# Who loads the routed sums, who adds them and who stores the result at the end of a mixture-of-experts kernel

## The chip, the cores and the metric

The kernel runs on one core of a Trainium2 chip. The metric is the device time of one execution in microseconds (us); lower is better. TensorE (PE) does matrix products, VectorE (DVE), ScalarE (ACT) and GpSimd (POOL) work on tiles, SyncE (SP) only issues transfers (DMAs). DMAs can be issued by SP, ACT or POOL, and a core's transfers are carried out by its 16 DMA engines.

## The reference

One Flamingo-like layer on 2048 tokens of width 256: three rounds of slot attention with a GRU, whose result is added to x, then a mixture-of-experts block with one shared expert and seven routed ones (two per token):

```python
def _L0_ffn_ref(x, shared_up, shared_gate, shared_down, routed_up, routed_gate, routed_down, router_w):
    out = _swiglu(flat, shared_gate, shared_up, shared_down)
    ...
    for e in range(E_ROUTED):
        eo = _swiglu(flat, routed_gate[e], routed_up[e], routed_down[e])
        routed = routed + combine[:, e:e + 1] * eo
    return (out + routed).reshape(orig_shape)
x = x + jnp.tanh(g_xattn[0]) * _L0_xattn_ref(_layernorm(x, axis=-1), ctx_1024, ...)
x = x + jnp.tanh(g_ffn[0]) * _L0_ffn_ref(_layernorm(x, axis=-1), ...)
```

## The kernel before

Tokens stand in 16 tiles of 128 rows (`NT`), four tiles to a chunk (`NC` = 4 chunks c0 to c3 of `CW` = 512 rows, 512 KB each). The tiles of x after attention stay in SBUF: `x1a` holds chunks 0 and 1, `x1b` chunks 2 and 3 (`hand.x1_tiles`).

The expert part works through a list of units (`KINDS`). Seven units "A" (`HEAD`) run the shared expert over 256 tokens each. The routed units "B" and "S" follow; each loads its expert's weights and its gathered rows. One last unit "L" runs the shared expert over the last 256 tokens (tiles 14 and 15, the second half of chunk 3). It is number `END` in the list. Every unit's work is cut into steps: a gate product and an up product on TensorE, an activation on ACT, a product on DVE, a split into high and low parts on ACT and DVE, and the down product on TensorE three steps later (`LAG`). After the list each engine goes through the last steps and then through the code of the tail.

Shared results are added to `x1a`/`x1b` by DVE (`add_shared`, L1901, which reads the result from PSUM, where it is called `quad`). Routed results go another way: ACT scales them into `y_rows`, and POOL scatter-adds these into a DRAM array `g.sums` ("routed") by indirect DMAs (`add_rows`, L2200), each counted by the semaphore `added`.

The tail is what the change touches. When the last scatter-add has landed, SP loads the four chunks of `g.sums` into `routed_here` (L1691), one semaphore per chunk. DVE adds each chunk to `x1a`/`x1b` (`add_routed`, L1895, one instruction of 128x1024 per chunk, semaphore `res_done`), then adds the shared result of unit "L" (L1901, 128x512, semaphore `y_added`). SP stores chunk after chunk as they become ready (L1698), the last one in two halves, because only tiles 14 and 15 depend on L1901. No scheduler is involved: each engine runs its instructions in the order in which the code is written, and semaphores tie the engines together.

Of the kernel before, what the change touches and what calls it, by code (L numbers as in the profile page):

```python
# [8 lines left out]
ALU = mybir.AluOpType  # L9
# [3 lines left out]
P = 128  # L13
# [4 lines left out]
CW = 512  # L18
NC = S // CW
NT = S // P  # L20
TPC = CW // P
# [16 lines left out]
TPU = UW // P  # L38
# [4 lines left out]
TAIL = 1  # L43
# [1521 lines left out]
def experts(nc, a, out, g):  # L1565
# [69 lines left out]
    rest, over, first, jump, limit = (tiny(n, [P, 8]) for n in ("rest", "over", "first", "jump", "limit"))  # L1635
    above = tiny("above", [P, ROUTED, ROUTED])
    spare = tiny("spare", [P, 1])
    (max_done, exp_done, taken_done, rank_pe, consts, tri_one, placed, units_known,
     low_shares, high_shares) = g.semaphores(
        "max_done", "exp_done", "taken_done", "rank_pe", "consts", "tri_one", "placed", "units_known",  # L1640
        "low_shares", "high_shares")

    ranks = outs[:, 3, 0:(NT + 1) * ROUTED].rearrange("p (t e) -> p t e", e=ROUTED)
    total = ranks[:, NT, :]
    LOGITS = (3, 11, 13, 15)
    CONSTS = 8 + 2 * SLOT_UNITS + 3
    routed = g.place("routed_here", [P, NT, D], F32, g.e_at + 6 * CW * 4)
    routed_here = g.semaphores(*(f"routed_here{c}" for c in range(NC)))
    res_done, result_stored = g.semaphores("res_done", "result_stored")

    def wide(x):

# [9 lines left out]
    def tiles_up_to(u):  # L1662

        return sum(tiles_of(v) for v in range(HEAD, u))
# [7 lines left out]
    def sync(sp):  # L1672
        def load_rows(u):
            if u >= HEAD + 2:
                sp.wait_ge(meta_done, u - 1 - HEAD)
            if u == HEAD:
                sp.wait_ge(scattered, 16 * 2 * NT)
            sp.dma_start(x_rows[:, u % 2, 0:tiles_of(u)], rows(g.in_dram, u)).then_inc(x_loaded[u % 2], 16)

        sp.wait_ge(units_known, 1)  # L1680
        sp.wait_ge(up_pe, X_AT // UW * FT)
        for u in range(HEAD - 1, END):
            e = sp.value_load(g.expert_of[0:1, u + 1 - HEAD:u + 2 - HEAD], min_val=0, max_val=ROUTED)
            for i in range(PIECES):
                if i == (4 if u + 1 == HEAD else 0) and u + 1 < END:
                    load_rows(u + 1)
                weight_piece(nc, a, sp, "load", g, u + 1, i, e)

        sp.wait_ge(added, 16 * tiles_up_to(END))
        for c in range(NC):  # L1690
            sp.dma_start(routed[:, c * TPC:(c + 1) * TPC, :], g.sums[c * CW:(c + 1) * CW, :].rearrange(  # L1691
                "(t p) d -> p t d", p=P)).then_inc(routed_here[c], 16)
        for first, last in ((0, TPC), (TPC, 2 * TPC), (2 * TPC, 3 * TPC), (3 * TPC, NT - TPU), (NT - TPU, NT)):
            if last < NT:
                sp.wait_ge(res_done, -(-last // TPC))
            else:
                sp.wait_ge(y_added, HEAD + TAIL)
            sp.dma_start(out[first * P:last * P, :].rearrange("(t p) d -> p t d", p=P), hand.x1_tiles(first, last)  # L1698
                         ).then_inc(result_stored, 16)
        sp.wait_ge(result_stored, 16 * (NC + 1))  # L1700

    def tensor(pe):
        def x_transposes(u):
# [121 lines left out]
    def scalar(act):  # L1825
        def high(k):
            if k >= SPLITS:
                act.wait_ge(down_pe, k + 1 - SPLITS)
            if small(k):
                act.wait_ge(turned_pe, SMALLS.index(k) + 1)  # L1830
                src = hid_turned
            else:
                act.wait_ge(hid_done, k + 1)
                src = hid[:, k % HIDDEN]
            nc.scalar.activation(hid_hi[:, k % SPLITS], src, ACT.Copy).then_inc(hi_done, 1)

        def take_y_rows(u):

            act.wait_ge(down_pe, FIRST[u + 1])
            act.wait_ge(meta_done, u - HEAD + 1)  # L1840
            if u > HEAD:
                act.wait_ge(added, 16 * tiles_up_to(u))
            for i in range(tiles_of(u)):
                ins = nc.scalar.activation(y_rows[:, i, :], outs[:, u % 2, i * D:(i + 1) * D], ACT.Copy,  # L1844
                                           scale=share_of[:, u % 4, i:i + 1])
            ins.then_inc(y_rows_done, 1)

        def x_high(u):

            act.wait_ge(x_cols_pe, u + 1)  # L1850
            at, n = columns_at(u), tiles_of(u) * P
            nc.scalar.activation(x_hi[:, :, at:at + n], turned[:, :, 0:n], ACT.Copy).then_inc(x_hi_done, 1)

        def step(k):
            u, f = STEP[k]
            if k >= 2 and small(k - 2):
                high(k - 2)
            if k >= HIDDEN:
                act.wait_ge(hid_done, k + 1 - HIDDEN)
            act.wait_ge(gate_pe, k + 1)  # L1860
            nc.scalar.activation(act_g[:, k % HIDDEN], gates[:, k % 2, :], ACT.Silu).then_inc(act_done, 1)  # L1861
            if f == LAG and HEAD < u <= END:
                take_y_rows(u - 1)
            if u == HEAD and f == 5:
                act.wait_ge(y_added, HEAD)
                act.sem_inc(y_rows_done, HEAD)
            if k == 19:
                act.wait_ge(max_done, 1)
                nc.scalar.activation(flat(probs[:]), flat(probs[:]), ACT.Exp).then_inc(exp_done, 1)
            if k and not small(k - 1):  # L1870
                high(k - 1)
            if k in (9, 11, 13):
                hand.high_columns(act, (k - 7) // 2)
            if f == (2 if small(k) else 6) and HEAD <= u + 1 < END:
                x_high(u + 1)
            if piece_at(u, f):
                weight_piece(nc, a, act, "high", g, *piece_at(u, f))

        act.sem_inc(x_hi_done, HEAD)
        for k in range(len(STEP)):  # L1880
            step(k)
        high(len(STEP) - 1)

    def vector(dve):
        def low(k):
# [6 lines left out]
        def add_routed(c):  # L1892
            dve.wait_ge(routed_here[c], 16)
            tiles = hand.x1_tiles(c * TPC, (c + 1) * TPC)
            nc.vector.tensor_tensor(tiles, tiles, routed[:, c * TPC:(c + 1) * TPC, :], ALU.add).then_inc(res_done, 1)  # L1895
# [289 lines left out]
        for k in range(len(STEP)):  # L2185
            step(k)
        low(len(STEP) - 1)
        for c in range(NC):
            add_routed(c)
        dve.drain()  # L2190
        add_shared(END, HEAD)

    def gpsimd(pool):
        def add_rows(u):

            pool.wait_ge(y_rows_done, u + 1)
            if u > HEAD:
                pool.wait_ge(added, 16 * tiles_up_to(u))
            for i in range(tiles_of(u)):
                nc.gpsimd.indirect_dma_start(  # L2200
                    g.sums[:, :], bass.IndirectOffsetOnAxis(ap=target[:, u % 4, i:i + 1], axis=0), y_rows[:, i, :], None,
                    compute_op=ALU.add).then_inc(added, 16)

        def scatter(i):

            k, t = i // NT, i % NT
            nc.gpsimd.indirect_dma_start(
                g.in_dram[:, :], bass.IndirectOffsetOnAxis(ap=g.place_of[:, k, t:t + 1], axis=0),
                g.xn[:, t, :], None).then_inc(scattered, 16)

        for e in range(8):
            nc.gpsimd.memset(numbers[:, e:e + 1], float(e - 8)).then_inc(consts, 1)
        nc.gpsimd.iota(number[:], [[P, NT]], base=1, channel_multiplier=1, allow_small_or_imprecise_dtypes=True
                       ).then_inc(consts, 1)
        nc.gpsimd.iota(nobody[:], [[1, 1]], base=S + 1, channel_multiplier=1, allow_small_or_imprecise_dtypes=True
                       ).then_inc(consts, 1)
        for u in range(HEAD, END):
            n = KINDS[:u].count("S")
            for of, no in enumerate((-1, n) if KINDS[u] == "S" else (u - HEAD - n, -1)):
                nc.gpsimd.memset(unit_no[:, of, u - HEAD:u - HEAD + 1], float(no)).then_inc(consts, 1)  # L2220

        nc.gpsimd.memset(tri[:], 1.0).then_inc(tri_one, 1)
        pool.wait_ge(tri_one, 1)
        nc.gpsimd.affine_select(out=tri[:], in_=tri[:], compare_op=ALU.is_gt, fill=0.0,
                                base=0, pattern=[[1, P]], channel_multiplier=-1).then_inc(consts, 1)
        pool.wait_ge(g.cleared, 16 * 4)
        pool.wait_ge(placed, 1)
        pool.wait_ge(low_shares, 1)
        for i in range(NT):
            scatter(i)  # L2230
        pool.wait_ge(high_shares, 1)
        for i in range(NT, 2 * NT):
            scatter(i)
        for u in range(HEAD, END):
            add_rows(u)

    ex = g.experts = Store()
    ex.sync, ex.tensor, ex.scalar, ex.vector, ex.gpsimd = sync, tensor, scalar, vector, gpsimd
# [44 lines left out]
```

## Time and profile before

| | |
|---|---|
| median of 3 runs | 1224.51 us (1223.85 to 1225.7) |
| the profiled execution | 1222.69 us |
| its span, first to last instruction | 1220.6 us |
| PE / DVE / ACT / POOL busy | 97% / 72% / 56% / 20% of the span |

The profile is of one execution, with a span 2.1 us shorter than that execution's own time. Times in rows are us from the span's start, unless marked ns. A letter q after an engine (SPq, ACTq) means the engine's queue of DMA issues and control instructions.

### The profile page before, as it was taken

How to read it: one execution, taken by the hardware profiler on the slowest of the kernel's cores; microseconds unless marked ns; L12 is line 12 of the kernel's file. 1: busy time of each engine (PE TensorE's matmuls, PEld its weight loads, DVE VectorE, ACT ScalarE, POOL GpSimd, SP SyncE). 2: the span in 40 equal slices, each digit the busy share in tenths (PEclk: the TensorE clock that was granted, in tenths of full speed). 3: DMA queues.
4: the chain of work that ended last, by engine and by line, in shares of the span. 5: the costliest groups of instructions: out<-in, count | busy, mean ns of one | idle time of the engine just before them, and what ended most of it. 6: DMA issues, size and time to landing. Idle time of an engine off the chain costs nothing.

```text
span 1220.6 us, 19941 instructions
## 1 busy us (share of the span) xinstructions
PE 1186.6 (97%) x7253; PEld 1044.6 (86%) x7253; DVE 878.9 (72%) x1640; ACT 683.7 (56%) x1105; POOL 247.2 (20%) x244
## 2 busy tenths in 40 slices
PE   5999999999999999999999999999999999999996
PEld 3788778877887888778787889999999999999996
DVE  6587745766876576687776776646888888888884
ACT  5677633336665333476653233335777777777772
POOL 3431004410000252000014510063111212112121
PEclk9999999999999999999999999999999999999998
DMA  4200029100000100000113000045587888878854
GB/s 141 95 1 1 1 66 166 38 1 1 1 1 1 35 1 1 1 1 1 70 35 104 1 1 2 1 152 163 182 247 235 249 253 226 253 236 240 257 156 147
DMA packets 61998, 114.75 MB, mean 94 GB/s; under 512 B 5709, under 2 KB 39886, under 8 KB 61902
## 3 DMA queue, kind: packets, MB, share of 16 engines
q1 hardware_dynamic: 53758, 104.26, 28.5%
q0 software_dynamic: 7008, 9.21, 4.1%
q8 instruction: 58, 0.95, 0.3%
q14 instruction: 38, 0.31, 0.1%
q10 hardware_dynamic: 1136, 0.02, 0.1%
HBM read 95.02 MB, written 18.45 MB: 93 GB/s over the span
## 4 chain that ended last, share of the span: by engine, by line
PE 87%; DVE 4%; ACT 4%; issue 2%; DMA 2%; DVEq 1%; POOLq 0%; POOL 0%; SPq 0%; ACTq 0%
PE quad L108 27%; PE quad L109 27%; PE quad L110 27%; PE quad L851 1%; ACT E L978 1%; PE quad L868 1%; PE quad L1709 1%; DMA routed<-y_rows,target 1%; ACT E L984 1%; DVE ring_lo L1116 1%; ACT ring_hi L973 1%; DMA routed_here<-routed 1%; PE quad L859 1%; PE quad L1766 1%; PE quad L423 0%
## 5 line engine op out<-in xcount | busy, mean ns | idle before, releaser
L1861 ACT ACTIVATE act_g<-quad 128x256 f32<-128x256 f32 x216 | 83.0, 385 | 161.8 <-PE quad L110 161.3
L108 PE MATMUL quad<-h_hi,a_hi 128*128 128x256 f32 x480 | 137.3, 286 | 1.3 <-DVE hid L1931 1.3
L1931 DVE TENSOR_TENSOR hid<-act_g,quad 128x256 f32<-128x256 f32 x216 | 90.2, 418 | 65.3 <-PE quad L110 60.2
L109 PE MATMUL quad<-h_hi,a_lo 128*128 128x256 f32 x480 | 135.9, 283 | 0.0
L110 PE MATMUL quad<-h_lo,a_hi 128*128 128x256 f32 x480 | 135.7, 283 | 0.0
L108 PE MATMUL quad<-ring_hi,v_hi 128*128 128x512 f32 (+1 forms) x312 | 125.2, 401 | 4.0 <-DVE ring_lo L1116 3.0
L978 ACT ACTIVATE E<-E,neg_max,key_rstd 128x2048 f32<-128x2048 f32 (+1 forms) x39 | 81.9, 2100 | 78.6 <-DVE neg_max L1105 78.6
L2200 POOL DMA_INDIRECT routed<-y_rows,target x38 | 64.8, 1704 | 300.1 <-ACT y_rows L1844 295.3
L1116 DVE TENSOR_TENSOR ring_lo<-E,ring_hi 128x512 fp32r<-128x512 f32 (+1 forms) x156 | 108.9, 737 | 23.1 <-ACT ring_hi L973 22.6
L108 PE MATMUL quad<-h_hi,k_hi 128*128 128x512 f32 (+1 forms) x312 | 124.7, 400 | 0.7 <-DVE mx L1096 0.7
L109 PE MATMUL quad<-h_hi,k_lo 128*128 128x512 f32 (+1 forms) x312 | 123.2, 395 | 0.0
L109 PE MATMUL quad<-ring_hi,v_lo 128*128 128x512 f32 (+1 forms) x312 | 122.1, 391 | 0.0
L110 PE MATMUL quad<-h_lo,k_hi 128*128 128x512 f32 (+1 forms) x312 | 121.9, 391 | 0.0
L110 PE MATMUL quad<-ring_lo,v_hi 128*128 128x512 f32 (+1 forms) x312 | 121.8, 390 | 0.0
L1316 POOL TENSOR_TENSOR u_lo<-u_f,u_hi 128x512 fp32r<-128x512 f32 x24 | 38.0, 1604 | 397.9 <-ACT u_hi L989 397.9
L973 ACT ACTIVATE ring_hi<-E 128x512 fp32r<-128x512 f32 (+1 forms) x156 | 92.4, 625 | 42.6 <-PE quad L110 41.0
L1096 DVE CUSTOM_DVE_ANT_0 E<-quad,rstd_all 128x1024 f32<-128x1024 f32 (+1 forms) x78 | 94.5, 1222 | 26.5 <-PE quad L110 15.8
L1369 DVE TENSOR_TENSOR b_lo<-w_raw,b_hi 128x1024 fp32r<-128x1024 f32 x72 | 87.9, 1221 | 10.5 <-ACT b_hi L1366 10.5
L108 PEld LDWEIGHTS quad<-h_hi,a_hi 128*128 128x128 f32 x480 | 91.8, 191 | 1.6 <-DVE hid L1931 1.5
L109 PEld LDWEIGHTS quad<-h_hi,a_lo 128*128 128x128 f32 x480 | 91.9, 191 | 0.0
L110 PEld LDWEIGHTS quad<-h_lo,a_hi 128*128 128x128 f32 x480 | 91.8, 191 | 0.0
L1369 DVE TENSOR_TENSOR a_lo<-w_raw,a_hi 128x1024 fp32r<-128x1024 f32 x66 | 80.6, 1221 | 9.4 <-ACT a_hi L1366 8.4
(289 smaller groups left out, 3306.8 us busy)
## 6 DMA issues: line engine op xcount, KB each, us to landing
w_raw<-in_w SPq DMA_DIRECT2D x138, 512.0 KB, 4.8
expert_in<-zeros SPq DMA_DIRECT2D x2, 2451.0 KB, 29.4
ex_rows<-expert_in SPq DMA_DIRECT2D x16, 258.0 KB, 4.6
racc<-rinv SPq DMA_DIRECT2D x12, 256.0 KB, 3.9
a_raw<-in_w SPq DMA_DIRECT2D x6, 512.0 KB, 4.9
x_rows<-in_x SPq DMA_DIRECT2D x4, 512.0 KB, 7.9
routed<-zeros SPq DMA_DIRECT2D x2, 1024.0 KB, 19.9
routed_here<-routed SPq DMA_DIRECT2D x4, 512.0 KB, 5.5
```

Source lines behind the costliest of these rows:

```text
L108: nc.tensor.matmul(dst, w_hi, m_hi, start=start, stop=False)
L109: nc.tensor.matmul(dst, w_lo, m_hi, start=False, stop=False)
L110: return nc.tensor.matmul(dst, w_hi, m_lo, start=False, stop=stop)
L973: nc.scalar.activation(ring_hi[0:r, n % RING, :], piece(t, c, r), ACT.Copy).then_inc(hi_done, 1)
L978: nc.scalar.activation(tile_of(t, r), tile_of(t, r), ACT.Exp, bias=neg_max[0:r, p:p + 1], scale=g.key_rstd[0:r, t:t + 1], accum_out=zsum[0 ...
L1096: nc.vector.tensor_tensor_reduce(out=E[0:r, :, slot, :], in0=quad[0:r, 2 * h:2 * h + 2, :], in1=rstd_all[0:r, 2 * h * CW:(2 * h + 2) * CW] ...
L1116: nc.vector.tensor_tensor(ring_lo[0:r, n % RING, :], piece(t, c, r), ring_hi[0:r, n % RING, :].bitcast(F32), ALU.subtract).then_inc(lo_don ...
L1316: ins = nc.gpsimd.tensor_tensor(u_lo[c][:, e, :], u_f[c % 2][:, e, :], u_hi[c][:, e, :].bitcast(F32), ALU.subtract)
L1369: nc.vector.tensor_tensor(g.w_lo[w][m][:, cols], raw, g.w_hi[w][m][:, cols].bitcast(F32), ALU.subtract).then_inc(g.w_split[k], 1)
L1861: nc.scalar.activation(act_g[:, k % HIDDEN], gates[:, k % 2, :], ACT.Silu).then_inc(act_done, 1)
L1931: nc.vector.tensor_tensor(hid[:, k % HIDDEN], act_g[:, k % HIDDEN], gates[:, 2 + k % 2, :], ALU.mult).then_inc(hid_done, 1)
L2200: nc.gpsimd.indirect_dma_start(g.sums[:, :], bass.IndirectOffsetOnAxis(ap=target[:, u % 4, i:i + 1], axis=0), y_rows[:, i, :], None, compu ...
```

## The change

The tail's transfers are shared out: SP loads chunks 0 and 2 and later stores them; ACT, at the end of its program, loads chunks 1 and 3 and stores them. Every store is one of 512 KB; the last chunk is no longer stored in halves. Chunk 1 is added on POOL, in four instructions of 128x256 behind the last scatter-add, with a semaphore `res_pool` of its own. DVE adds chunk 0, then the shared result of unit "L", then chunks 2 and 3. A semaphore `tri_one` is merged into `consts`, with the wait for it at the same place.

```diff
-        sp.wait_ge(added, 16 * tiles_up_to(END))
-        for c in range(NC):
-            sp.dma_start(routed[:, c * TPC:(c + 1) * TPC, :], g.sums[c * CW:(c + 1) * CW, :].rearrange(
-                "(t p) d -> p t d", p=P)).then_inc(routed_here[c], 16)
-        for first, last in ((0, TPC), (TPC, 2 * TPC), (2 * TPC, 3 * TPC), (3 * TPC, NT - TPU), (NT - TPU, NT)):
-            if last < NT:
-                sp.wait_ge(res_done, -(-last // TPC))
-            else:
-                sp.wait_ge(y_added, HEAD + TAIL)
-            sp.dma_start(out[first * P:last * P, :].rearrange("(t p) d -> p t d", p=P), hand.x1_tiles(first, last)
-                         ).then_inc(result_stored, 16)
-        sp.wait_ge(result_stored, 16 * (NC + 1))
+        for c in (0, 2):
+            load_sums(sp, c)
+        for c in (0, 2):
+            store(sp, c)
+        sp.wait_ge(result_stored, 16 * NC)
+
+    def load_sums(eng, c):
+
+        eng.wait_ge(added, 16 * tiles_up_to(END))
+        eng.dma_start(routed[:, c * TPC:(c + 1) * TPC, :], g.sums[c * CW:(c + 1) * CW, :].rearrange(
+            "(t p) d -> p t d", p=P)).then_inc(routed_here[c], 16)
+
+    def store(eng, c):
+        if c == 1:
+            eng.wait_ge(res_pool, 1)
+        else:
+            eng.wait_ge(res_done, max(c, 1))
+        eng.dma_start(out[c * CW:(c + 1) * CW, :].rearrange("(t p) d -> p t d", p=P),
+                      hand.x1_tiles(c * TPC, (c + 1) * TPC)).then_inc(result_stored, 16)
...
         high(len(STEP) - 1)
+        for c in (1, 3):
+            load_sums(act, c)
+        for c in (1, 3):
+            store(act, c)
...
         low(len(STEP) - 1)
-        for c in range(NC):
-            add_routed(c)
+        add_routed(0)
+        add_shared(END, HEAD)
         dve.drain()
-        add_shared(END, HEAD)
+        add_routed(2)
+        add_routed(3)
...
         for u in range(HEAD, END):
             add_rows(u)
+        pool.wait_ge(y_added, HEAD)
+        pool.wait_ge(routed_here[1], 16)
+        for t in range(TPC, 2 * TPC):
+            tile = hand.x1_tiles(t, t + 1)
+            ins = nc.gpsimd.tensor_tensor(tile, tile, routed[:, t:t + 1, :], ALU.add)
+        ins.then_inc(res_pool, 1)
```

Since no other instruction moves, the order of each engine differs only at its end. SP's end before, with the semaphore that each row waits for (`x2` stands for two rows alike):

```order
383 L1691 DMA routed_here<-routed 128x4x256 [waits added]
384 L1691 DMA routed_here<-routed 128x4x256 x3
385 L1698 DMA out<-x1a 128x4x256 [waits res_done] x2
386 L1698 DMA out<-x1b 128x4x256 [waits res_done]
387 L1698 DMA out<-x1b 128x2x256 [waits res_done]
388 L1698 DMA out<-x1b 128x2x256 [waits y_added]
```

SP's end now:

```order
383 L1698 DMA routed_here<-routed 128x4x256 [waits added] x2
384 L1706 DMA out<-x1a 128x4x256 [waits res_done]
385 L1706 DMA out<-x1b 128x4x256 [waits res_done]
```

Of nine DMAs on SP four are left. The other four (the halves have become one) stand now at the end of ACT, behind its last split of `hid`:

```order
951 L1868 ACTIVATE act_g<-quad 128x256 [waits gate_pe,hid_done]
952 L1842 ACTIVATE hid_hi<-hid 128x256 [waits hid_done,down_pe] x2
953 L1698 DMA routed_here<-routed 128x4x256 [waits added] x2
954 L1706 DMA out<-x1a 128x4x256 [waits res_pool]
955 L1706 DMA out<-x1b 128x4x256 [waits res_done]
```

The store of chunk 3 (row 955) stands behind the store of chunk 1 (row 954), which waits for POOL. DVE's end before:

```order
1480 L1895 TENSOR_TENSOR x1a<-x1a,routed_here 128x1024 [waits routed_here0]
1481 L1895 TENSOR_TENSOR x1a<-x1a,routed_here 128x1024 [waits routed_here1]
1482 L1895 TENSOR_TENSOR x1b<-x1b,routed_here 128x1024 [waits routed_here2]
1483 L1895 TENSOR_TENSOR x1b<-x1b,routed_here 128x1024 [waits routed_here3]
1484 L1901 SCALAR_TENSOR_TENSOR x1b<-quad,tg_f,x1b 128x512 [waits down_pe]
```

And now:

```order
1480 L1906 TENSOR_TENSOR x1a<-x1a,routed_here 128x1024 [waits routed_here0]
1481 L1912 SCALAR_TENSOR_TENSOR x1b<-quad,tg_f,x1b 128x512 [waits down_pe]
1482 L1906 TENSOR_TENSOR x1b<-x1b,routed_here 128x1024 [waits routed_here2]
1483 L1906 TENSOR_TENSOR x1b<-x1b,routed_here 128x1024 [waits routed_here3]
```

The add of the shared result has moved from the end to the second place, and the add of chunk 1 has left DVE.

## Rows read from the trace of the kernel before

**Rows 1.** The page: span, and each engine's busy time and share

```profile
span 1220.6 us, 19941 instructions
PE 1186.6 (97%) x7253; PEld 1044.6 (86%) x7253; DVE 878.9 (72%) x1640; ACT 683.7 (56%) x1105; POOL 247.2 (20%) x244
```

**Rows 2.** The chain that ended last, from 1202 us: start, us, what

```profile
1202.44 4.03 DMA routed<-y_rows,target
...
1206.49 0.38 SPq L1691
...
1206.91 0.51 SPq L1691
...
1208.01 6.91 DMA routed_here<-routed
...
1214.94 1.22 DVE x1b L1895
...
1216.27 0.75 DVE x1b L1901
```

**Rows 3.** The tail in stretches: busy by engine, PE clock, DMA share, GB/s

```profile
1207.40:1207.60 0.20, 0.20 (x4) 0.20 (x3) 0.00 (x0) 0.05 (x1) 0.00 (x0) 1.00 0.15 51
...
1208.20:1208.40 0.20, 0.20 (x4) 0.20 (x3) 0.16 (x1) 0.04 (x1) 0.00 (x0) 1.00 0.29 20
...
1208.60:1208.80 0.20, 0.20 (x4) 0.20 (x4) 0.20 (x2) 0.05 (x1) 0.00 (x0) 1.00 0.83 236
...
1212.00:1213.00 1.00, 0.00 (x0) 0.00 (x0) 1.00 (x1) 0.00 (x0) 0.00 (x0) 1.00 1.09 346
...
1216.00:1217.00 1.00, 0.00 (x0) 0.00 (x0) 0.90 (x2) 0.00 (x0) 0.00 (x0) 0.50 1.10 391
...
1208.60:1219.60 11.00, 2.39 (x20) 2.18 (x19) 6.47 (x8) 0.42 (x1) 0.00 (x0) 0.73 1.08 369
...
1219.60:1219.80 0.20, 0.00 (x0) 0.00 (x0) 0.00 (x0) 0.00 (x0) 0.00 (x0) 0.50 0.67 231
```

**Rows 4.** SP's DMA issues of the tail, merged, in order of time

```profile
1206.49 2.03 SPq L1691 DMA_DIRECT2D routed_here<-routed  x4
1211.74 1.88 SPq L1698 DMA_DIRECT2D out<-x1a  x2
1214.74 2.68 SPq L1698 DMA_DIRECT2D out<-x1b  x3
```

**Rows 5.** Issue to landing: the loads of L1691, then L1698 from 1216.9 on

```profile
DMA to landing us min/median/max: 4.0/5.5/6.9
...
L1698 SPq DMA_DIRECT2D out<-x1b x1: 372/372/372, 1217.0 to 1217.0; - x1
...
DMA to landing us min/median/max: 3.1/3.1/3.1
```

**Rows 6.** VectorE's last instructions in order of time

```profile
1209.20 0.42 DVE L1889 TENSOR_TENSOR hid_lo<-hid,hid_hi 128x256 fp32r<-128x256 f32 x1 [0.21 <-ACT hid_hi L1835]
1210.48 1.22 DVE L1895 TENSOR_TENSOR x1a<-x1a,routed_here 128x1024 f32<-128x1024 f32 x1 [0.86 <-DMA routed_here<-routed]
1211.98 1.23 DVE L1895 TENSOR_TENSOR x1a<-x1a,routed_here 128x1024 f32<-128x1024 f32 x1 [0.27 <-DMA routed_here<-routed]
1213.49 1.23 DVE L1895 TENSOR_TENSOR x1b<-x1b,routed_here 128x1024 f32<-128x1024 f32 x1 [0.28 <-DMA routed_here<-routed]
```

**Rows 7.** ScalarE's last instruction, and when its queue got to the end

```profile
1208.75 0.42 ACT L1835 ACTIVATE hid_hi<-hid 128x256 fp32r<-128x256 f32 x1 [0.52 <-DVE hid L1931]
...
L201 ACTq DRAIN x1: 427/427/427, 1208.8 to 1208.8; - x1
```

**Rows 8.** GpSimd's two-input instructions of 128x256, early in the kernel

```profile
57.87 0.74 POOL L689 TENSOR_TENSOR v_lo<-ctx_rows,v_hi 128x256 fp32r<-128x256 f32 x1
...
69.98 2.72 POOL L689 TENSOR_TENSOR v_lo<-ctx_rows,v_hi 128x256 fp32r<-128x256 f32 x1
...
73.58 2.60 POOL L689 TENSOR_TENSOR v_lo<-ctx_rows,v_hi 128x256 fp32r<-128x256 f32 x3
```

**Rows 9.** VectorE beside the first two of these

```profile
57.22 1.22 DVE L1096 CUSTOM_DVE_ANT_0 E<-quad,rstd_all 128x1024 f32<-128x1024 f32 x1
...
69.81 2.29 DVE L1126 TENSOR_TENSOR racc<-racc,E 128x2048 f32<-128x2048 f32 x1
```

**Rows 10.** DMA queues of the page: packets, MB, share of 16 engines

```profile
q1 hardware_dynamic: 53758, 104.26, 28.5%
...
q10 hardware_dynamic: 1136, 0.02, 0.1%
```

More of the change, by code:

```diff
@@ L1637, in experts @@
     spare = tiny("spare", [P, 1])
-    (max_done, exp_done, taken_done, rank_pe, consts, tri_one, placed, units_known,
+    (max_done, exp_done, taken_done, rank_pe, consts, placed, units_known,
      low_shares, high_shares) = g.semaphores(
-        "max_done", "exp_done", "taken_done", "rank_pe", "consts", "tri_one", "placed", "units_known",
+        "max_done", "exp_done", "taken_done", "rank_pe", "consts", "placed", "units_known",
         "low_shares", "high_shares")
@@ L1645, in experts @@
     LOGITS = (3, 11, 13, 15)
-    CONSTS = 8 + 2 * SLOT_UNITS + 3
+    CONSTS = 8 + 2 * SLOT_UNITS + 4
     routed = g.place("routed_here", [P, NT, D], F32, g.e_at + 6 * CW * 4)
     routed_here = g.semaphores(*(f"routed_here{c}" for c in range(NC)))
-    res_done, result_stored = g.semaphores("res_done", "result_stored")
+    res_done, res_pool, result_stored = g.semaphores("res_done", "res_pool", "result_stored")
     def wide(x):
@@ L2220, in gpsimd @@
                 nc.gpsimd.memset(unit_no[:, of, u - HEAD:u - HEAD + 1], float(no)).then_inc(consts, 1)
-        nc.gpsimd.memset(tri[:], 1.0).then_inc(tri_one, 1)
-        pool.wait_ge(tri_one, 1)
+        nc.gpsimd.memset(tri[:], 1.0).then_inc(consts, 1)
+        pool.wait_ge(consts, CONSTS - 1)
         nc.gpsimd.affine_select(out=tri[:], in_=tri[:], compare_op=ALU.is_gt, fill=0.0,
```

## The prediction, made before the changed kernel ran

> **What bounds the kernel now.** The page comes first: TensorE is busy 97% of a span of 1220.6 us [rows 1], so almost the whole kernel is matrix products, which this change doesn't touch. What it touches is the stretch behind the last scatter-add. So the second view is the chain of waits, read from the end [rows 2]. The last scatter-add is issued at 1202.44 and lands 4.03 us later. SP issues the first load of the sums at 1206.49. The chain then hangs on the fourth load, issued at 1208.01 and landed after 6.91 us, at 1214.92. Then come the add of chunk 3 (1.22) and the shared add (0.75). The last store is issued at 1217.0 and lands 3.1 us later, at 1220.1 [rows 5]; the span ends 0.5 us after that. The tail is thus 1220.6 - 1206.49 = 14.1 us, and no change to it can touch the rest.
>
> The chain names adds and issues. The third view asks whether these or the transfers set the pace: the tail in short stretches [rows 3]. Packets begin about 1207.5, 1.0 us behind the first issue, but only trickle (20 GB/s around 1208.3). From 1208.6 on the DMA engines are full, at a share of about 1.09, and stay full until about 1219.7. The mean over 1208.6 to 1219.6 is 369 GB/s. That is all there is to move: four loads and four chunks of stores, 4.19 MB, at 369 GB/s 11.4 us, of which a little went ahead of 1208.6. Loads run at 346 GB/s, so a chunk of 524 KB takes 1.5 us; stores at 391, 1.35 us. VectorE confirms it: its adds start at 1210.48, 1211.98 and 1213.49, 1.5 us apart, and wait each time for the load [rows 6].
>
> So the DMA engines bound the tail. The adds on DVE keep pace with the loads, and each of SP's issues (2.03 us for four [rows 4]) lies behind transfers under way. A tail of 4.19 MB can't end sooner by moving adds or issues. It ends later if the engines run dry before the last store is issued.
>
> **The change, part by part.**
>
> *Loads.* SP issues chunk 0 at 1206.49 as before and chunk 2 at 1206.91, where chunk 1 was [rows 2]. ACT doesn't issue at 1206.5: its two loads stand behind its last split, and its queue gets to its end at 1208.8 [rows 7]. So chunk 1 goes out at 1208.8 (1.9 us later than now) and chunk 3 at about 1209.3 (1.3 us later than now, after an issue of 0.5, as on SP). This costs nothing in throughput, since chunks 0 and 2 keep the engines full until 1208.6 + 3.0 = 1211.6. It saves nothing either: the issue time that is shared out was covered.
>
> *Order of arrival.* ACT's transfers go through a queue of their own: the page has small ones of ACT in q10 beside SP's in q1 [rows 10]. Before, all eight went one behind the other. How two such queues share is not shown in this trace for large transfers. Bounds: in order of issue, chunk 1 lands at 1213.4 and chunk 3 at 1214.9; with half of the rate for each queue, ACT's half rate lasts from its start until SP's queue is empty. I take the half. ACT's packets start between 1209.8 and 1210.9 (1.0 to 2.1 us behind the issue, as at 1206.49); I take 1210.4. Then chunk 2 ends at 1212.8, chunk 1 at 1213.4. From there chunk 3 shares with the store of chunk 0 (issued 1211.7) and ends at about 1216.2. With 0.3 from last packet to landing (1214.6 to 1214.92 now), chunk 2 lands at 1213.1, chunk 1 at 1213.7, chunk 3 at 1216.5, 1.6 us later than now.
>
> The Trainium skill's page "DMA: Bandwidth & Descriptors" (Issuing engines are not separate DMA queues) states that transfers issued by different engines run on the same 16 DMA engines and interleave, and that spreading issues only saves the issuing time. It speaks against this change. By it chunk 3 lands at 1216.5, by strict order of issue at 1214.9; POOL, below, makes the ends differ by only 0.3 us.
>
> *DVE.* Add of chunk 0: 1210.5 to 1211.7. The shared add next: TensorE's last product is done by then, so it runs 1211.75 to 1212.5. Add of chunk 2 at 1213.1 to 1214.4, and SP stores it at once. Add of chunk 3 at 1216.6, to 1217.8 at the earliest. Removed from the end: 0.75 and the drain. But chunk 3's load is later by more.
>
> *POOL.* This trace has no such add, but has two-input instructions of the same size: 0.74 us alone, 2.60 for three in a row beside VectorE, and once 2.72 for one [rows 8]. Four are 3.0 to 3.5 us, and more if VectorE stands in the way. What stands in the way is readable: the 0.74 began inside a VectorE instruction that reads PSUM and one SBUF tile. The 2.72 began 0.17 us behind a 2.29 us add of two SBUF tiles [rows 9] and ended 0.6 us behind it, about a whole instruction of its own: it was locked out.
>
> The Trainium skill's page "SBUF — State Buffer" (section "Who interferes with whom") has this as a rule: VectorE with two SBUF inputs and GpSimd reading SBUF exclude each other for a whole instruction. The trace agrees (2.72 against 0.74).
>
> The adds of chunks 2 and 3 both read two SBUF tiles. The first holds POOL from 1213.7 to 1214.4, then four adds of 0.74 end at 1217.4. ACT then issues the store of chunk 1 at 1217.4, and behind it that of chunk 3, at 1218.6 (its add, of 1.2 us, waits for POOL's last one).
>
> *The end.* Until then the engines have four loads and two stores: 4 x 1.5 + 2 x 1.35 = 8.7 us from 1208.6, so they run dry at 1217.3. Half of the result, two chunks, is not even issued. The chunks' packets start 1.0 to 2.1 us behind 1217.4. A store in an idle queue isn't in the trace; I take 1.1, near the 1.0 of first packets, because the trickle behind these was on a load. So: 1217.4 + 1.1 = 1218.5; two stores of 1.35 = 2.7, to 1221.2; from the last packet to the span's end 0.9, as now (1219.7 to 1220.6): 1222.1. Against 1220.6 that is **+1.5 us**.
>
> The merged semaphore costs nothing: the same wait behind the same instruction, far ahead of the tail.
>
> In the profiled execution this makes 1222.69 + 1.5 = 1224.2. That one lay 1.8 below the median; the median goes from 1224.51 to **1226.0**.
>
> **The rivals.**
>
> *Slower by over 0.2% (2.45 us).* One mechanism: the lock between POOL and VectorE on chunk 3. If VectorE gets in ahead of POOL's last add, or more of them stretch to the 0.87 of the row of three, the store of chunk 1 goes out at 1217.9 to 1218.6. Everything behind it follows: 1218.6 + 1.1 + 2.7 + 0.9 = 1223.3, +2.7; with a start of 2.1 instead of 1.1, +3.7, median 1227.2 to 1228.2. It decides from an issue at about 1218.4. For it: the load of chunk 3 lands within 1 us of POOL's end. Against: the collision must take nearly a whole add.
>
> *No loss.* The engines never run dry: the queues share unevenly, chunk 1 lands by 1212.5, VectorE's add of chunk 2 doesn't fall on it, POOL is done at 1215.5. Then the two stores queue behind the others as now: -0.3 (stores at 391 throughout) to +0.5, median 1224.2 to 1225.0. For it: full engines lose nothing by another order. Against: ACT issues chunk 1 only at 1208.8.
>
> *Faster by over 0.2%.* Two queues at once draw more from the engines. To end 2.45 us sooner, 4.19 MB must go in 8.6 us, 487 GB/s; the best stretch here has 391. Median 1221.9 at most.
>
> **How the numbers follow.** My forecast (+0.5 to +2.45) has 0.58, no loss 0.16, slower 0.22, faster 0.04. A change of 0.2%, 2.45 us, is about what a measurement of this kernel can tell from none, so the first two are "same": 0.74. The range leaves out a tenth at either side: 1224.0 (the no-loss case but its lower end) to 1228.2 (the locked case with the slow start).
>
> **What would show it.** ACT's loads issued at 1208.8 or later, chunk 3's landing at 1216 or later; POOL's four adds ending at 1217 or later, one of them well over 0.74 beside a VectorE add; a gap in the DMA share between 1217 and 1219; the last two stores issued within 1.3 us of each other, and nothing of VectorE in the chain's end but the add of chunk 3. I am wrong if the DMA share stays at 1.09 until the end (no gap), if the share rises above 1.1 with both queues at work, or if chunk 1 lands well before 1213.

## The result

The changed kernel takes 1227.51 us (median of 20 runs, 1225.96 to 1232.86), the kernel before 1225.7 us (median of 20, 1223.03 to 1228.77, the three runs shown above among them). The ratio is 1.0021, 95% interval 1.0012 to 1.003: slower by about 2.6 us (1.5 to 3.7); the two medians alone differ by 1.8. The time lies in the forecast range and its size beside the forecast's 1.5 us, but the likeliest case was "no change that can be told", and this one can: the interval leaves out 1.

### The profile after

The page of the changed kernel, and the DMA queues that answer to [rows 10]:

```profile
span 1225.8 us, 19944 instructions
PE 1189.3 (97%) x7253; PEld 1044.6 (85%) x7253; DVE 877.3 (72%) x1639; ACT 683.7 (56%) x1105; POOL 250.8 (20%) x248
...
q1 hardware_dynamic: 51630, 102.16, 27.6%
...
q10 hardware_dynamic: 3248, 2.11, 0.6%
```

Two MB have moved from SP's queue to ACT's. The span is 5.2 us longer, but 1.4 us of that comes before the tail: the first load of the sums goes out at 1207.92 instead of 1206.49, and of the change only the merged semaphore lies there. Executions scatter by more than that: over all profiles of this document the first load goes out between 1205.5 and 1211.1 in kernels without the merge, between 1206.8 and 1212.8 in kernels with it. So all tails below are counted in one profile, from the first load of the sums to the span's end. **Before: 1220.6 - 1206.49 = 14.1 us. After: 1225.8 - 1207.92 = 17.9 us**, 3.8 more; a second profile of the changed kernel gave 17.2. Single executions differ by about a microsecond; the ratio over many runs is the smaller and surer number.

The chain that ended last (start, us, what), which answers to [rows 2]:

```profile
1210.29 5.53 DMA routed_here<-routed
...
1215.96 0.72 POOL x1a L2252
1216.68 0.69 POOLq L201
1217.37 2.37 POOL x1a L2252 x2
```

It does not end on VectorE or a store. It goes from ACT's load of chunk 1 (issued 2.37 us into the tail) into GpSimd's adds and stops there (the piece POOLq L201 is a closing row of GpSimd's queue, which begins while the adds still run; more on it below). The same stretch by engine, in order of time (SP, ACT's queue, DVE, POOL), answers to [rows 4, 6]:

```profile
1207.92 0.93 SPq L1698 DMA_DIRECT2D routed_here<-routed  x2
1213.62 0.38 SPq L1706 DMA_DIRECT2D out<-x1a  x1
1215.60 0.38 SPq L1706 DMA_DIRECT2D out<-x1b  x1
...
1210.29 0.95 ACTq L1698 DMA_DIRECT2D routed_here<-routed  x2
1219.77 0.38 ACTq L1706 DMA_DIRECT2D out<-x1a  x1
1220.19 0.52 ACTq L1706 DMA_DIRECT2D out<-x1b  x1
...
1212.36 1.23 DVE L1906 TENSOR_TENSOR x1a<-x1a,routed_here 128x1024 f32<-128x1024 f32 x1 [1.22 <-DMA routed_here<-routed]
...
1217.25 1.22 DVE L1906 TENSOR_TENSOR x1b<-x1b,routed_here 128x1024 f32<-128x1024 f32 x1 [1.68 <-DMA routed_here<-routed]
...
1215.96 3.78 POOL L2252 TENSOR_TENSOR x1a<-x1a,routed_here 128x256 f32<-128x256 f32 x4 [10.26 <-DMA routed_here<-routed]
```

VectorE was done with chunk 3 at 1218.5, but its store stands behind that of chunk 1 on ACT and goes out at 1220.19. The four adds of GpSimd one by one (ns min/median/max):

```profile
L2252 POOL TENSOR_TENSOR x1a<-x1a,routed_here x4: 717/722/1735, 1216.0 to 1219.0; 128x256 f32<-128x256 f32 x4
```

Three took 0.72 us; one, the third, took 1.74, 1.0 us more, with VectorE's add of chunk 3 (1.22 us, two tiles of SBUF) in its way. And the DMA engines in three stretches (last two columns: share, GB/s), to be read against [rows 3]:

```profile
1216.00:1218.50 2.50, 0.00 (x0) 0.00 (x0) 1.22 (x1) 0.00 (x0) 2.50 (x3) 0.50 1.08 383
1218.50:1220.70 2.20, 0.00 (x0) 0.00 (x0) 0.00 (x0) 0.00 (x0) 1.24 (x2) 0.50 0.12 43
1220.70:1223.80 3.10, 0.00 (x0) 0.00 (x0) 0.00 (x0) 0.00 (x0) 0.00 (x0) 0.50 1.00 336
```

The engines are all but dry for 2.2 us and then move the last two stores. Last come the closing instructions of each engine's queue (L201, the end of the program's block, where each queue has a DRAIN row), first of the kernel before, then of the changed one. COMPARE_BRANCH is SP's first row behind its wait for the stores; the rows with an arrow are waits of SP (us in total, times, longest):

```profile
L201 POOLq DRAIN  x1: 9625/9625/9625, 1200.3 to 1200.3; - x1
...
L201 SPq COMPARE_BRANCH  x1: 38/38/38, 1220.2 to 1220.2; - x1
...
SPq L201 <- PEq L201: 0.2, 1, 0.2
```

```profile
L201 PEldq DRAIN  x1: 1243/1243/1243, 1211.3 to 1211.3; - x1
L201 POOLq DRAIN  x1: 9512/9512/9512, 1216.0 to 1216.0; - x1
L201 DVEq DRAIN  x1: 1258/1258/1258, 1217.3 to 1217.3; - x1
L201 ACTq DRAIN  x1: 150/150/150, 1220.8 to 1220.8; - x1
L201 SPq COMPARE_BRANCH  x1: 38/38/38, 1224.3 to 1224.3; - x1
...
SPq L201 <- PEq L201: 1.3, 1, 1.3
```

A DRAIN row begins when the queue gets to it, with the last instructions still running. Before, GpSimd's last instruction ended at 1204.2 and its drain at 1200.3 + 9.6 = 1209.9, 5.7 us behind and long before the end. Now its last add ends at 1219.74 and its drain at 1216.0 + 9.5 = 1225.5. SP's wait for the stores was over at 1224.3, and SP then waited 1.3 us more for the other queues (before 0.2). The view puts this wait down to TensorE's queue, but the drains of TensorE, VectorE and ScalarE were over by 1212.6, 1218.6 and 1221.0; only GpSimd's was still open. The program's end waits for GpSimd's drain.

### The profile page after: what moved, and what is told of

Read it like the earlier page. It is cut to its first block, busy times and chain, and to the rows that moved or that the text cites. A ratio compares the mean times of both kernels' runs of the same rounds, so it can differ in the third digit from the quotient of the medians.

```text
span 1225.8 us, 19944 instructions
## 1 busy us (share of the span) xinstructions
PE 1189.3 (97%) x7253; PEld 1044.6 (85%) x7253; DVE 877.3 (72%) x1639; ACT 683.7 (56%) x1105; POOL 250.8 (20%) x248
## 4 chain that ended last, share of the span: by engine, by line
PE 89%; DVE 4%; ACT 3%; DMA 2%; issue 1%; DVEq 1%; POOL 0%; SPq 0%; POOLq 0%; ACTq 0%
PE quad L108 28%; PE quad L109 28%; PE quad L110 27%; PE quad L851 1%; ACT E L978 1%; PE quad L868 1%; PE quad L1716 1%; ACT E L984 1%; DVE ring_lo L1116 1%; DMA x_rows<-in_x 1%; ACT ring_hi L973 1%; PE quad L859 1%; PE quad L395 1%; PE quad L1773 1%; DVE E L1096 0%
## 5 line engine op out<-in xcount | busy, mean ns | idle before, releaser
L1369 DVE TENSOR_TENSOR b_lo<-w_raw,b_hi 128x1024 fp32r<-128x1024 f32 x72 | 88.0, 1222 | 10.2 <-ACT b_hi L1366 10.1
L1900 DVE TENSOR_TENSOR hid_lo<-hid,hid_hi 128x256 fp32r<-128x256 f32 x192 | 80.5, 419 | 9.9 <-ACT hid_hi L1842 9.9
```

The source lines that it names most:

```text
L1369: nc.vector.tensor_tensor(g.w_lo[w][m][:, cols], raw, g.w_hi[w][m][:, cols].bitcast(F32), ALU.subtract).then_inc(g.w_split[k], 1)
L1900: nc.vector.tensor_tensor(hid_lo[:, k % SPLITS], src, hid_hi[:, k % SPLITS].bitcast(F32), ALU.subtract).then_inc(lo_done, 1)
```

## The experiments

Theories, as they were put before the runs. **Theory 1:** GpSimd's late adds, one of them locked by VectorE, let the DMA engines run dry, and GpSimd's closing drain holds the end. **Theory 2:** the same without the drain. **Theory 3:** ACT's late loads on a second queue cost the time.

| kernel | tail, us | GpSimd's last instruction ends, into the tail | ratio to before (95%) |
|---|---|---|---|
| before | 14.1 | - | |
| changed | 17.9 | 11.8 | 1.0021 (1.0012 to 1.003) |
| changed_again | 17.2 | 11.1 | 1.0021 (1.0005 to 1.0037) |
| add1_on_vector | 14.9 | - | 0.9988 (0.9972 to 1.0004) |
| loads_on_sync | 15.5 | 9.5 | 1.001 (0.9995 to 1.0024) |
| late_pool_memset | 16.0 | 9.9 | 1.0011 (0.9996 to 1.0027) |
| store3_first | 18.4 | 12.4 | 1.0023 (1.0004 to 1.0041) |
| add3_behind_pool | 16.1 | 10.1 | 1.0024 (1.0012 to 1.0036) |
| shared_early | 14.2 | - | 1.0004 (0.9989 to 1.002) |
| loads_split | 15.5 | - | 1.002 (1.0005 to 1.0035) |
| stores_split | 14.3 | - | 1.0002 (0.9987 to 1.0017) |
| sums_seeded | 10.6 | - | 0.9978 (0.9964 to 0.9991) |
| seeded_store_scalar | 10.5 | - | 0.9961 (0.9945 to 0.9976) |
| seeded_row_copy | 10.5 | - | 0.9967 (0.9951 to 0.9982) |

The tails tell more than most of the ratios, whose intervals are 1 to 2 us to either side. But each tail is of one profiled execution, and the two of the changed kernel differ by 0.7 us: a smaller difference between two tails says little by itself. In all six profiles in which GpSimd works in the tail, the span ends 6.0 to 6.1 us behind its last instruction.

**GpSimd left out.**

```diff
         dve.drain()
         add_routed(2)
+        add_routed(1)
         add_routed(3)
...
-        pool.wait_ge(routed_here[1], 16)
-        for t in range(TPC, 2 * TPC):
```

> The changed kernel, but chunk 1 is added by VectorE (order: chunk 0, shared, chunk 2, chunk 1, chunk 3) and GpSimd does nothing in the tail; loads and stores stay split between SyncE and ScalarE. The tail is counted from SyncE's first load of the sums to the span's end: 14.1 us before, 17.9 us in the changed kernel. Theory 1 (GpSimd's late, locked adds let the DMA engines run dry, and GpSimd's closing drain, 5.7 us behind its last instruction, holds the end): the tail is back at 14.1 to 14.7 us, the time within 0.1% of the kernel before. Theory 2 (the same without the drain: the last store's landing sets the end): the same. Theory 3 (ScalarE's loads, issued 2.4 us late on a second queue, cost the time): the tail stays at 16 us or more, 0.15% above the kernel before.

The tail is 14.9 us, 3.0 less than in the changed kernel and 0.8 above before: slightly over what theories 1 and 2 gave, far from theory 3's 16. The first load and the last store of this run:

```profile
core 0 of [0], span 1221.7 us
...
1206.83 0.93 SPq L1698 DMA_DIRECT2D routed_here<-routed  x2
...
1217.20 0.38 ACTq L1703 DMA_DIRECT2D out<-x1b  x1
```

The last store goes out 10.4 us into the tail instead of 12.3. GpSimd's part carries most of the loss. This kernel has the merged semaphore too and isn't slower than the one before (0.9988), so the merge isn't the cause.

**All loads on SyncE.**

```diff
-        for c in (0, 2):
+        for c in range(NC):
             load_sums(sp, c)
...
-        for c in (1, 3):
-            load_sums(act, c)
```

> The changed kernel, but SyncE issues all four loads in the order 0, 1, 2, 3; GpSimd still adds chunk 1, stores still split. Chunk 1 then lands 5.5 us into the tail and GpSimd is done at 8.5 to 9.7 us, so the stores keep the DMA engines full. Theory 1: GpSimd's drain ends 5.7 us behind that, the tail is 14.5 to 15.7 us, with SyncE done ahead of GpSimd at the close. Theory 2 and theory 3: the last store's landing sets the end, 14.1 us.

15.5 us. GpSimd began 5.7 us into the tail and ended at 9.5; with 6.0 behind that, 15.5. But the stores were later than theory 1 had it too: VectorE's adds of chunks 2 and 3, which both fell on GpSimd's, took 3.45 us for two, and SP was through only 0.3 us ahead of GpSimd. This run alone doesn't part the theories.

**One idle instruction on GpSimd.**

```diff
         for u in range(HEAD, END):
             add_rows(u)
+        pool.wait_ge(res_done, NC)
+        nc.gpsimd.memset(spare[:], 0.0)
```

> The kernel before with one more instruction: GpSimd waits for VectorE's four routed adds and then sets 128x1 elements that nobody reads to zero (0.1 us), about 9.8 us into the tail. Nothing waits for it. Theory 1 (closing drain of 5.7 us behind GpSimd's last instruction): the tail grows from 14.1 to about 15.8 us, +1.7 us, a ratio of 1.0014. Theory 2 and theory 3: 14.1 us, a ratio of 1.000.

This one parts them. The memset, and the queues at the close:

```profile
1220.13 0.10 POOL L2237 MEMSET spare<- 128x1 f32 x1 [12.04 <-DVE x1b L1895]
...
L201 POOLq DRAIN  x1: 5905/5905/5905, 1220.1 to 1220.1; - x1
...
L201 SPq COMPARE_BRANCH  x1: 38/38/38, 1224.2 to 1224.2; - x1
...
SPq L201 <- PEq L201: 1.9, 1, 1.9
```

SP was through 13.9 us into the tail, as in the kernel before (1220.2 - 1206.49 = 13.7). Nobody uses the memset's result. Yet the tail grew from 14.1 to 16.0 us: 0.1 us of work with a drain until 1226.0. Theories 2 and 3 have no room for it. The ratio (1.0011) fits the 1.0014 that theory 1 gave, but its interval includes 1; what shows the drain is the trace.

**ScalarE's stores swapped.**

```diff
-        for c in (1, 3):
+        for c in (3, 1):
             store(act, c)
```

> The changed kernel with ScalarE's two stores swapped: chunk 3 before chunk 1, so that chunk 3 leaves when VectorE has added it (10.6 us into the tail instead of 12.3). Theory 1: GpSimd's last add ends where it did, 11.8 us into the tail, and its drain 5.7 us later: the tail stays at 17.7 to 17.9 us although the last store lands about 1.5 us earlier. Theory 2: the tail ends 0.5 us behind the last landing, at 15.0 to 15.6 us. Theory 3: no change, 17.9 us, with the last landing where it was.

```profile
1219.05 0.39 ACTq L1706 DMA_DIRECT2D out<-x1b  x1
1220.31 0.38 ACTq L1706 DMA_DIRECT2D out<-x1a  x1
...
1216.53 3.75 POOL L2252 TENSOR_TENSOR x1a<-x1a,routed_here 128x256 f32<-128x256 f32 x4 [10.93 <-DMA routed_here<-routed]
...
L201 POOLq DRAIN  x1: 9482/9482/9482, 1216.6 to 1216.6; - x1
L201 SPq COMPARE_BRANCH  x1: 38/38/38, 1223.5 to 1223.5; - x1
```

The stores were through 15.6 us into the tail, 0.8 sooner than in the changed kernel (1224.3 - 1207.92 = 16.4), in the direction that I wrote, with about half of the 1.5 us. But the tail was 18.4 us, where theory 2 would have ended it 0.5 us behind the landing: chunk 1 landed 0.6 later in this execution, GpSimd ended 12.4 us into the tail, 6.0 before the span's end, and SP waited 2.6 us. With the drain on the path the order of the stores is worth nothing.

**The lock taken away.** VectorE waits with chunk 3 until GpSimd is done.

```diff
         add_routed(2)
+        dve.wait_ge(res_pool, 1)
         add_routed(3)
```

> The changed kernel, but VectorE waits for GpSimd's last add of chunk 1 before it adds chunk 3, so that the two engines never read two tiles of SBUF at once there. If the lock is what stretched GpSimd's fourth add from 0.72 to 1.74 us, all four now take 0.72, GpSimd is done 1.0 us sooner (2.9 us instead of 3.8), and with the drain of 5.8 us behind it the tail is 16.8 to 17.0 us instead of 17.9, although VectorE's last add ends 1.2 us later. Rival (the fourth add is slow for another reason, or the drain doesn't matter and VectorE's later add sets the end): 17.9 us or more.

```profile
L2253 POOL TENSOR_TENSOR x1a<-x1a,routed_here x4: 723/723/723, 1220.1 to 1222.1; 128x256 f32<-128x256 f32 x4
```

All four adds took 0.72 us, 2.77 together instead of 3.78. The lock costs 1.0 us (of the third add, not the fourth as the expectation says). The tail is 16.1, lower than expected since chunk 1 also arrived 0.7 us sooner than in the changed kernel. The ratio shows no gain (1.0024); an effect of 1 us is within its interval. VectorE's add of chunk 3 now ends 0.8 us later, but the stores were through at 14.7 us instead of 16.4, and again the drain came last. The lock is a part of the loss, and 2.0 us of tail over the kernel before are left without it.

**Each part of the change alone, on the kernel before.**

```diff
+        add_routed(0)
+        add_shared(END, HEAD)
+        dve.drain()
-        for c in range(NC):
+        for c in range(1, NC):
             add_routed(c)
-        dve.drain()
-        add_shared(END, HEAD)
```

> The kernel before with one part of the change alone: VectorE adds the shared result of the last unit behind chunk 0 instead of at the end; all DMAs on SyncE, all adds on VectorE, five stores as before. Theory 1 (the DMA engines bound the tail as long as they are full): the last add ends 0.8 us sooner, but the engines are full until 13.2 us into the tail either way, so the tail is 13.8 to 14.1 us, a ratio of 1.000. Rival (the chain of the last add sets the end): 13.3 us.

```profile
core 0 of [0], span 1220.9 us
...
1206.69 2.03 SPq L1691 DMA_DIRECT2D routed_here<-routed  x4
```

14.2 us: the last add ends 9.7 us into the tail instead of 10.5, and that gives nothing, as it must if the DMA engines are what bounds the tail.

```diff
-        for c in range(NC):
-            sp.dma_start(routed[:, c * TPC:(c + 1) * TPC, :], ...
+        for c in (0, 2):
+            load_sums(sp, c)
...
         high(len(STEP) - 1)
+        for c in (1, 3):
+            load_sums(act, c)
```

> The kernel before with one part of the change alone: ScalarE loads chunks 1 and 3 at the end of its program, SyncE chunks 0 and 2; adds and stores as before, VectorE's order 0, 1, 2, 3, shared. Theory 1: chunk 1 lands 8.0 us into the tail instead of 5.5, the adds of chunks 1, 2, 3 and the shared one follow each other to 12.6 us, the engines run dry for about 0.7 us, and the tail is 14.9 to 15.4 us, a ratio of 1.0007. Rival (late loads are covered, as the prediction had it): 14.1 us.

15.5 us, +1.4, just above the expected 14.9 to 15.4; VectorE waits 2.25 us for chunk 1, and then the stores come late:

```profile
1217.24 1.23 DVE L1901 TENSOR_TENSOR x1a<-x1a,routed_here 128x1024 f32<-128x1024 f32 x1 [2.25 <-DMA routed_here<-routed]
...
1217.00:1218.00 1.00, 0.00 (x0) 0.00 (x0) 0.76 (x1) 0.00 (x0) 0.00 (x0) 1.00 1.10 378
1218.00:1219.00 1.00, 0.00 (x0) 0.00 (x0) 1.00 (x2) 0.00 (x0) 0.00 (x0) 1.00 0.64 223
1219.00:1220.00 1.00, 0.00 (x0) 0.00 (x0) 1.00 (x2) 0.00 (x0) 0.00 (x0) 0.50 0.60 209
1220.00:1221.00 1.00, 0.00 (x0) 0.00 (x0) 0.90 (x2) 0.00 (x0) 0.00 (x0) 0.50 1.02 337
```

So theory 3 was not all wrong: late loads cost something where the adds wait for them in order. In add1_on_vector the adds follow the order of arrival (0, 2, 1, 3), and 0.6 of the 1.4 us are gone; that is no more than two profiles of one kernel differ by, so the order as the reason is likely, not shown.

```diff
-        for first, last in ((0, TPC), (TPC, 2 * TPC), (2 * TPC, 3 * TPC), (3 * TPC, NT - TPU), (NT - TPU, NT)):
+        store(sp, 0, TPC)
+        store(sp, 2 * TPC, 3 * TPC)
...
+        for first, last in ((TPC, 2 * TPC), (3 * TPC, NT - TPU), (NT - TPU, NT)):
+            store(act, first, last)
```

> The kernel before with one part of the change alone: SyncE stores chunks 0 and 2, ScalarE chunk 1 and the two halves of chunk 3; loads and adds as before. Theory 1: every store is issued when its add is done, as before, the DMA engines stay full, the tail is 14.0 to 14.3 us, a ratio of 1.000. Rival (two queues of stores cost time by themselves): 15 us or more.

14.3 us: two queues of stores cost nothing by themselves.

**The changed kernel once more.**

> The changed kernel once more, for a second profile and a second ratio in another session. Theory 1: GpSimd's four adds take 2.8 to 3.8 us depending on whether VectorE's add of chunk 3 falls on the last of them, GpSimd is done 10 to 12.4 us into the tail and the tail is 6.1 us more than that, 16.1 to 18.5 us; a ratio of 1.001 to 1.003.

17.2 us, and again 1.0021; the third of the four adds took 1.77 us, and chunk 1 was there 0.7 us sooner.

**Fewer bytes.** If the tail is bound by 4.19 MB, moving fewer must help where moving issues doesn't. The array of sums starts as x plus the shared results of the first seven units, and the tail copies 14 of its 16 tiles straight to the output; the last two are loaded, get their last shared result from VectorE and are stored. This moves 2.36 MB (1.84 + 0.26 + 0.26) in place of 4.19, but it also takes away the four adds of VectorE and most of the waits between load, add and store.

```diff
-                    sp.dma_start(g.sums[0:S, h * P:(h + 1) * P].rearrange("(t p) d -> p t d", p=P),
-                                 g.zeros[:, 0:P].unsqueeze(1).broadcast_to([P, NT, P])).then_inc(g.cleared, 16)
...
+        pool.wait_ge(y_added, HEAD)
+        for c in range(NC):
+            pool.dma_start(g.sums[c * CW:(c + 1) * CW, :].rearrange("(t p) d -> p t d", p=P),
+                           hand.x1_tiles(c * TPC, (c + 1) * TPC)).then_inc(seeded, 16)
+        pool.wait_ge(seeded, 16 * NC)
         for u in range(HEAD, END):
             add_rows(u)
...
+        sp.dma_start(out[0:TOP, :].rearrange("(p t) d -> p t d", p=P), g.sums[0:TOP, :].rearrange(
+            "(p t) d -> p t d", p=P)).then_inc(result_stored, 16)
```

> A kernel from the kernel before with half the bytes in the tail. The DRAM array of sums is no longer filled with zeros; GpSimd writes x with the shared results of the first seven units into it before the first scatter-add. In the tail SyncE copies 14 tiles of it straight to the output (1.84 MB, DRAM to DRAM), loads the last two tiles (0.26 MB), VectorE adds the last shared result in one instruction, and SyncE stores these two. GpSimd does nothing in the tail. Theory 1 (the tail is bound by the bytes behind the last scatter-add, 369 GB/s): the copy needs 5.0 us, TensorE ends 4.5 us in, the last store lands at about 9 us, the tail is 9.0 to 10.0 us instead of 14.1, -4 to -5 us, a ratio of 0.996 to 0.997. Rival (a copy from DRAM to DRAM moves each byte twice and runs at half the rate): the tail is 13 to 14 us, a ratio of 1.000.

```profile
1206.62 0.38 SPq L1688 DMA_DIRECT2D routed_here<-routed  x1
1207.04 0.61 SPq L1690 DMA_DIRECT2D out<-routed  x1
1212.04 0.41 SPq L1693 DMA_DIRECT2D out<-x1b  x1
...
1214.00:1217.20 3.20, 0.00 (x0) 0.00 (x0) 0.00 (x0) 0.00 (x0) 0.00 (x0) 0.50 0.11 37
```

10.6 us, 3.5 less than before: faster, though less than theory 1 gave (9 to 10). That bytes alone do this isn't shown, since the chain got shorter as well; that a shorter chain without fewer bytes gives nothing is what shared_early showed, for one add. The copy landed after 7.3 us, and the last store took 4.7 us for 256 KB where it had taken 3.1, with the engines almost idle at the end. Two tries at that remainder:

```diff
-        sp.wait_ge(y_added, HEAD + TAIL)
-        sp.dma_start(out[TOP:S, :]...
+        act.wait_ge(y_added, HEAD + TAIL)
+        act.dma_start(out[TOP:S, :]...
```

> sums_seeded with the last store issued by ScalarE instead of SyncE. There it took 4.7 us to land behind the copy on the same queue. If it was held behind the copy, it now shares the engines with the copy's rest and lands in 3.1 to 3.6 us, and the copy lands 0.7 us later: the tail is 9.3 to 10.0 us instead of 10.6. Rival (the store itself is slow, or the engines are simply full): 10.4 to 10.8 us.

```diff
-        sp.dma_start(out[0:TOP, :].rearrange("(p t) d -> p t d", p=P), ...
+        sp.dma_start(out[0:TOP, :].rearrange("(t p) d -> p t d", p=P), ...
```

> sums_seeded with the copy cut into rows of 1 KB over 14 tiles instead of 128 pieces of 14 KB. If the large pieces leave the DMA engines unevenly loaded at the end, this evens them out and the tail is 9.3 to 10.0 us instead of 10.6. Rival (1 KB rows cost more for each byte, as the 1 KB rows of loads and stores run at 350 to 390 GB/s): the copy lands as late or later, the tail is 10.6 us or more.

Both tails are 10.5 us, and the last store took 4.6 and 4.7 us in them: neither its queue nor the cut of the copy is the cause, which stays open. The three versions can't be told apart. All are faster than the kernel before by 0.2 to 0.4% (2.7 to 4.8 us), and so faster than the changed one.

## Why the prediction was right or wrong

*What bounds the tail: right.* Full DMA engines until 0.9 us before the end; in shared_early a shorter chain of adds gave nothing, and sums_seeded, with fewer bytes and fewer steps, is shorter by 3.5 us.

*ACT's late issue: right.* Expected 2.3 us into the tail, found 2.37. That it costs nothing in throughput held, but not that it costs nothing: loads_split lost 1.4 us, because the adds wait for chunk 1 and so the stores come late.

*Arrivals: right in kind.* The queues shared the engines. Chunk 1 landed 7.9 us into the tail (expected 7.2), chunk 3 at 9.3 (expected 10.0), chunk 2 ahead of both. Of the signs that I had named all came but this one: "at 1216 or later" is 9.5 us into the tail.

*VectorE and the lock: right, priced in the rival.* My sum let GpSimd wait 0.7 us at the start and take 3.0; it didn't wait at the start, since chunk 1 came 0.7 us later, and took 3.8, with one add stretched by 1.0 us. GpSimd was done 11.8 us into the tail instead of 10.9. This is the mechanism of the "slower" rival, to which I gave 0.22; it put the turn at a store issued at 1218.4, 11.9 us into the tail, and that is where it was (11.85). By the Trainium skill's page "SBUF — State Buffer" (section "Who interferes with whom") a VectorE instruction with two SBUF inputs and a GpSimd instruction that reads SBUF contend, and the lock is exclusive; the trace agrees (1.74 against 0.72, and 0.72 four times with VectorE held back).

*The end: this step failed.* I added, from the last packet to the span's end, "0.9, as now". That took for granted that the last store's landing still ended the program. It didn't: GpSimd's drain, over 5.7 us behind GpSimd's last instruction, was the last thing, and it cost about 1.1 us beyond the last landing. The row was in the trace of before, ending at 1209.9, covered by 10 us of other work; I moved the last instruction of GpSimd by 13 us (1204.2 to 1217.4) and didn't ask what is behind it in its queue. With that row my own schedule would have ended at 1217.4 + 5.7 = 1223.1 for the drain and, with the 0.3 us that these profiles have from there to the span's end, at 1223.4: +2.8 us instead of +1.5. The run late_pool_memset shows the step alone: 0.1 us of work, late on GpSimd, lengthened the tail by 1.9 us. Two smaller misses: the last two stores ran at 336 GB/s, not 391 (3.1 us instead of 2.7), and their packets began 0.9 us behind the issue, not 1.1.

Together: GpSimd later 0.9, stores and landing 0.3, drain 1.1 make 2.3 us on top of the expected 1.5, which is the 3.8 us of the profile. Told from what ended last: the stores were through 2.7 us later than before (16.4 against 13.7 us into the tail), and the drain added 1.1. The 2.6 us of the many runs lies between, just over the 0.2% that I had set as the bound of "same", with an interval (1.5 to 3.7) that reaches to both sides of it. That the time still lies in the forecast range owes to its width: the range took in the locked case as well.

## What to carry to other kernels

Before sharing out the end of a kernel over more engines, ask whether the transfers are already full: here no other sharing out made the tail shorter, and the kernel that moved fewer bytes, in fewer steps, did. When an engine that was long idle gets the last work, what closes its queue comes onto the path too; look for its drain in the trace of before. And an add shared out to GpSimd next to VectorE's adds of two SBUF tiles is paid for on one of the two.

## What the runs showed of the hardware

- GpSimd's closing drain was over 5.7 to 5.8 us behind its last instruction, whether that was an indirect DMA (1204.2 to 1209.9), an add (1219.74 to 1225.5) or a memset of 0.1 us (1220.23 to 1226.0); in the three kernels with the seeded array it was 5.3 to 5.4 us (in sums_seeded 1204.3 to 1209.7). Where this work was the last, the span ended 6.0 to 6.1 us behind it. VectorE's and ScalarE's queues closed within 0.3 us of their work. Every kernel here has indirect DMAs on GpSimd ahead of the drain; whether it is as long without them wasn't tried.
- Behind a stretch in which the DMA engines were dry, stores of 1 KB rows ran at about 340 GB/s (336 over 3.1 us in the changed kernel, 332 to 349 in the full single us of changed_again, loads_on_sync and store3_first), against 378 to 391 in stores without one. Why wasn't tried.
- A DRAM-to-DRAM copy did not run at half the rate: 1.84 MB landed in 7.3 us in all, where half of the tail's 369 GB/s would need 10 us for the bytes alone.
